# Reordering the opening of a fused transformer block: q,k,v by halves, weight rounding by chunks, loads in another order

### Which function is being tuned?

```python
def ada_rms(x, t, w, tw):
    n = x * rsqrt(mean(x ** 2, axis=-1) + 1e-6)
    return n * (w * (1.0 + t @ tw.T))[:, None, :]

h = ada_rms(x, cond, ln1_w, ln1_tw)
q, k, v = h @ Wq.T, h @ Wk.T, h @ Wv.T        # 8 heads of 32; k and v have one head
q, k = rope(q, pos), rope(k, pos)
ctx = softmax(q @ k.T / sqrt(32)) @ v         # within each sequence of 32
x = x + ctx @ Wo.T
h = ada_rms(x, cond, ln2_w, ln2_tw)
out = x + (silu(h @ Wg.T) * (h @ Wu.T)) @ Wd.T  # inner width 1024
```

### What was edited?

TensorE: the q,k,v of tiles (2,0) and (3,0) are split into their two accumulating matmuls, with other work between them; the scale matmuls of norm 2 are split in two; `context(0,0)` goes ahead of `turn_probs(0,1)`. ScalarE: gate weights are rounded one chunk at a time, the chunks spread between other steps; `copy_probT(0,0)` goes ahead of `exps(0,1)`; the copies of group 3's q,k,v go into the loop. VectorE: the first tile's `turn_b` leaves the scale out and `join` puts it in; group 1's steps are reordered. GpSimd: `modulate_x(2)` goes ahead of `power_1`, and three `low_gu` instead of two go ahead of `power_2`. Loads: x by groups, in another order.

```diff
@@ -148,8 +148,8 @@
 
 
         in_small, in_pos, in_pa, in_wqkv, in_pb = (sem(n) for n in ("in_small", "in_pos", "in_pa", "in_wqkv", "in_pb"))
-        in_xt = [sem(f"in_xt{n}") for n in range(3)]
-        in_xk = [sem(f"in_xk{n}") for n in range(2)]
+        in_xt = [sem(f"in_xt{n}") for n in range(GROUPS)]
+        in_xk = [sem(f"in_xk{n}") for n in range(GROUPS - 1)]
         in_wgu = [sem(f"in_wgu{n}") for n in range(4)]
         in_wd = [sem(f"in_wd{n}") for n in range(2)]
         out_done = sem("out_done")
@@ -196,15 +196,17 @@
             sp.dma_start(wqkv[:, :, :], w_qkv).then_inc(in_wqkv, 16)
             sp.wait_ge(in_pa, 16)
             sp.dma_start(xt[:, 1], xT[:, 1]).then_inc(in_xt[1], 16)
-            sp.dma_start(xk[:, 0:2 * CT, :], x_tok[:, 0:2 * CT]).then_inc(in_xk[0], 16)
+            sp.dma_start(xk[:, CT:2 * CT, :], x_tok[:, CT:2 * CT]).then_inc(in_xk[1], 16)
+            sp.dma_start(xt[:, 2], xT[:, 2]).then_inc(in_xt[2], 16)
             sp.dma_start(pb[:, :], pack_b).then_inc(in_pb, 16)
-            sp.dma_start(xt[:, 2:GROUPS], xT[:, 2:GROUPS]).then_inc(in_xt[2], 16)
+            sp.dma_start(xt[:, 3], xT[:, 3]).then_inc(in_xt[3], 16)
             sp.dma_start(wgu[:, 0:2, :], w_gu[:, 0:2]).then_inc(in_wgu[0], 16)
+            sp.dma_start(xk[:, 0:CT, :], x_tok[:, 0:CT]).then_inc(in_xk[0], 16)
             for n in range(1, 4):
                 sp.dma_start(wgu[:, 2 * n:2 * n + 2, :], w_gu[:, 2 * n:2 * n + 2]).then_inc(in_wgu[n], 16)
             for n in range(2):
                 sp.dma_start(wd[:, 4 * n:4 * n + 4, :], w_d[:, 4 * n:4 * n + 4]).then_inc(in_wd[n], 16)
-            sp.dma_start(xk[:, 2 * CT:TILES, :], x_tok[:, 2 * CT:TILES]).then_inc(in_xk[1], 16)
+            sp.dma_start(xk[:, 2 * CT:TILES, :], x_tok[:, 2 * CT:TILES]).then_inc(in_xk[2], 16)
             for g in range(GROUPS - 1):
                 sp.wait_ge(final_ready, CT * (g + 1))
                 sp.dma_start(out_v[:, bass.ds(g * CT, CT), :], xk[:, bass.ds(g * CT, CT), :]).then_inc(out_done, 16)
@@ -291,17 +293,18 @@
                 for _ in range(n):
                     pe.matmul(ps_d[:, 0:HIDDEN], dense[:, 0:P], dense[:, :], start=True, stop=True)
 
-            def norm_scale(n):
+            def norm_scale(n, f0, f1):
 
 
                 w, loaded, bank = ((tw1, in_pa, ps_t[:, :]), (tw2, in_pb, ring(1)))[n]
                 pe.wait_ge(loaded, 16)
-                for f in range(KH):
+                for f in range(f0, f1):
                     for k in range(KH):
                         mm = pe.matmul(bank[:, span(f, 1, WIDE)], w[:, k, span(f, 1, P)],
                                        pa[:, A_COND + k * BATCH:A_COND + k * BATCH + WIDE],
                                        start=(k == 0), stop=(k == KH - 1))
-                mm.then_inc(mod_ps, 1)
+                if f1 == KH:
+                    mm.then_inc(mod_ps, 1)
 
             def sum_squares(c):
 
@@ -312,8 +315,16 @@
                 mm.then_inc(ssT_ready, 1)
 
             def qkv(g, c):
-
-
+                qkv_part(g, c, 0)
+                qkv_part(g, c, 1)
+
+            def qkv_part(g, c, k):
+
+
+                if k:
+                    pe.matmul(bank_qkv(g, c), hx[:, g, k, span(c, 1, P)], wqkv[:, k, :],
+                              start=False, stop=True).then_inc(qkv_ready, 1)
+                    return
                 if g == 0:
                     pe.wait_ge(hx_ready[0], c + 1)
                     pe.wait_ge(in_wqkv, 16)
@@ -326,10 +337,7 @@
                     pe.wait_ge(mod_ready[1], 1)
                 if g == 3:
                     pe.wait_ge(ctxn_ready, c + 1)
-                for k in range(KH):
-                    mm = pe.matmul(bank_qkv(g, c), hx[:, g, k, span(c, 1, P)], wqkv[:, k, :],
-                                   start=(k == 0), stop=(k == KH - 1))
-                mm.then_inc(qkv_ready, 1)
+                pe.matmul(bank_qkv(g, c), hx[:, g, k, span(c, 1, P)], wqkv[:, k, :], start=True, stop=False)
 
             def scores(g, c0, n):
                 if g:
@@ -397,7 +405,7 @@
             def gate_up(g, m):
                 pe.wait_ge(h2_hi, CT * (g + 1))
                 if g == 0:
-                    pe.wait_ge(wgu_hi, m // 2 + 1)
+                    pe.wait_ge(wgu_hi, m + 1)
                     pe.wait_ge(wgu_lo, m + 1)
                 n = g * CHUNKS + m
                 if n < CT:
@@ -430,7 +438,7 @@
 
             pe.wait_ge(dense_ready, 1)
             busy(12)
-            norm_scale(0)
+            norm_scale(0, 0, KH)
             busy(5)
             sum_squares(0)
             qkv(0, 0)
@@ -440,17 +448,20 @@
             scores(0, 0, 1)
             qkv(1, 1)
             scores(0, 1, 1)
-            norm_scale(1)
+            norm_scale(1, 0, 1)
             turn_probs(0, 0, 1)
+            norm_scale(1, 1, KH)
+            context(0, 0, 1)
             turn_probs(0, 1, 1)
-            context(0, 0, 1)
+            qkv_part(2, 0, 0)
             context(0, 1, 1)
-            qkv(2, 0)
             project(0, 0, 1)
+            qkv_part(2, 0, 1)
             project(0, 1, 1)
             qkv(2, 1)
-            qkv(3, 0)
+            qkv_part(3, 0, 0)
             turn_x(0, 0, 1)
+            qkv_part(3, 0, 1)
             turn_x(0, 1, 1)
             qkv(3, 1)
 
@@ -542,17 +553,21 @@
             def turn_b(g, c):
 
                 t = g * CT + c
-                dve.wait_ge(rstd1_ready, t + 1)
                 dve.wait_ge(sin_ready, 2)
                 dve.wait_ge(qkv_ready, t + 1)
+                if t:
+                    dve.wait_ge(rstd1_ready, t + 1)
                 if g:
                     dve.wait_ge(qk_ready, CT * (g - 1) + c + 1)
                 q, b = halves(bank_qkv(g, c)[:, 0:QK]), halves(rot_b[:, c, :])
                 for half in range(2):
                     to, frm = span(half, 1, HALF), span(1 - half, 1, HALF)
-                    ins = dve.scalar_tensor_tensor(out=b[:, :, to], in0=q[:, :, frm], scalar=rstd1[:, t:t + 1],
-                                                   in1=sin[:, half, t, :].unsqueeze(1).broadcast_to([P, HEADS + 1, HALF]),
-                                                   op0=ALU.mult, op1=ALU.mult)
+                    turn = sin[:, half, t, :].unsqueeze(1).broadcast_to([P, HEADS + 1, HALF])
+                    if t:
+                        ins = dve.scalar_tensor_tensor(out=b[:, :, to], in0=q[:, :, frm], scalar=rstd1[:, t:t + 1],
+                                                       in1=turn, op0=ALU.mult, op1=ALU.mult)
+                    else:
+                        ins = dve.tensor_tensor(b[:, :, to], q[:, :, frm], turn, ALU.mult)
                 ins.then_inc(rotb_ready, 1)
 
             def turn_a(g, c):
@@ -573,7 +589,12 @@
                 dve.wait_ge(rot_ready, done(g, c, 1))
                 if (g, c) == (0, 1):
                     dve.wait_ge(rotb1_ready, 1)
-                dve.tensor_tensor(qk_rot[:, c, :], bank_qkv(g, c)[:, 0:QK], rot_b[:, c, :], ALU.add).then_inc(qk_ready, 1)
+                a, b = bank_qkv(g, c)[:, 0:QK], rot_b[:, c, :]
+                if (g, c) == (0, 0):
+                    dve.scalar_tensor_tensor(out=qk_rot[:, c, :], in0=b, scalar=rstd1[:, 0:1], in1=a, op0=ALU.mult,
+                                             op1=ALU.add).then_inc(qk_ready, 1)
+                else:
+                    dve.tensor_tensor(qk_rot[:, c, :], a, b, ALU.add).then_inc(qk_ready, 1)
 
             def turn_tile(g, c):
 
@@ -769,25 +790,24 @@
             take_max(0, 1, 1)
             take_below(0, 1, 1)
             turn_b(1, 0)
-            turn_a(1, 0)
             for c in range(CT):
                 invert(0, c, 1)
                 normalise(0, c, 1)
                 turn_ctx(0, c, 1)
-            join(1, 0)
             add_attention(0, 0)
+            turn_a(1, 0)
             add_attention(0, 1)
-            turn_tile(1, 0)
-            spread_k_tile(1, 0)
             turn_b(1, 1)
             turn_a(1, 1)
-            join(1, 1)
+            join(1, 0)
             modulate_x2(0, 0, 1)
             modulate_x2(0, 1, 1)
             low_x2(0, 0, 1)
             low_x2(0, 1, 1)
-            turn_tile(1, 1)
-            spread_k_tile(1, 1)
+            join(1, 1)
+            for c in range(CT):
+                turn_tile(1, c)
+                spread_k_tile(1, c)
             for g in range(GROUPS - 1):
                 a, b = g + 1, g + 2
                 gated(g, 0)
@@ -867,7 +887,7 @@
 
             def squares_1(g):
 
-                act.wait_ge(in_xk[g // 2], 16)
+                act.wait_ge(in_xk[min(g, 2)], 16)
                 for c in range(CT):
                     t = g * CT + c
                     act.activation(sq1[:, c, :], xk[:, t, :], ACT.Square, scale=float(HIDDEN) ** -0.5,
@@ -950,9 +970,9 @@
                     act.wait_ge(down_ready, CT * g)
                 act.activation(hf_h[:, m], hf[:, m], ACT.Copy).then_inc(hf_hi, 1)
 
-            def high_gu(n):
```

(34 more changed lines are left out.)

### What did one profiled run look like?

How to read it: one execution, slowest core, us unless ns; L and a number is a source line. 1 busy time by engine, 2 the same in 40 slices (tenths; PEclk the granted TensorE clock), 3 DMA queues, 4 the chain that set the end, 5 groups by cost and what they waited for, 6 DMA issues and landing times.

```text
span 107.1 us, 2359 instructions
## 1 busy us (share of the span) xinstructions
PE 102.3 (96%) x761; PEld 95.4 (89%) x761; DVE 72.7 (68%) x175; ACT 53.1 (50%) x141; POOL 51.8 (48%) x73
## 2 busy tenths in 40 slices
PE   5999789999999999999999999999999999999990
PEld 3876578769999999999999999999999999999990
DVE  1379779895876993698999837899954446556311
ACT  3155859997886246225762452346425524444300
POOL 1027494999999885205257351052523400555500
PEclk9999999999999999999999999999999999999999
DMA  2979999700000000000020000000200000200011
GB/s 61 280 196 317 422 418 421 294 18 0 0 3 0 6 0 0 0 0 6 0 101 0 0 0 9 0 0 0 98 6 0 0 0 0 101 6 0 0 49 49
DMA packets 3419, 7.66 MB, mean 72 GB/s; under 512 B 592, under 2 KB 1616, under 8 KB 3408
## 3 DMA queue, kind: packets, MB, share of 16 engines
q1 hardware_dynamic: 3120, 7.25, 18.4%
q10 hardware_dynamic: 288, 0.27, 1.1%
HBM read 6.47 MB, written 1.05 MB: 70 GB/s over the span
## 4 chain that ended last, share of the span: by engine, by line
PE 88%; DVE 7%; issue 2%; ACT 1%; DVEq 0%
PE ps_gu L412 43%; PE ps_a L375 4%; PE ps_a L283 4%; PE ps_a L285 4%; PE ps_d L283 4%; PE ps_d L284 4%; PE ps_a L284 4%; PE ps_d L285 4%; PE ps_s L385 3%; PE ps_d L292 3%; PE ps_t L385 2%; PE ps_s L342 2%; PE ps_t L301 2%; PE ps_s L348 2%; PE ps_t L394 1%
## 5 line engine op out<-in xcount | busy, mean ns | idle before, releaser
L1066 POOL TENSOR_TENSOR hf_l<-hf,hf_h 128x256 fp32r<-128x256 f32 x32 | 25.2, 790 | 38.7 <-ACT hf_h L951 38.7
L412 PE MATMUL ps_gu<-h_h,wgu_h 128*128 128x256 f32 x128 | 27.1, 293 | 0.0
L412 PE MATMUL ps_gu<-h_l,wgu_h 128*128 128x256 f32 x128 | 25.6, 282 | 0.0
L412 PE MATMUL ps_gu<-h_h,wgu_l 128*128 128x256 f32 x128 | 25.6, 281 | 0.0
L944 ACT ACTIVATE th<-ps_gu 128x256 f32<-128x256 f32 x32 | 12.2, 382 | 22.0 <-PE ps_gu L412 21.7
L412 PEld LDWEIGHTS ps_gu<-h_h,wgu_h 128*128 128x128 f32 x128 | 20.0, 189 | 0.8 <-ACT h_h L922 0.6
L728 DVE SCALAR_TENSOR_TENSOR sg<-th,ps_gu 128x256 f32<-128x256 f32 x32 | 13.3, 416 | 10.8 <-ACT th L944 10.6
L412 PEld LDWEIGHTS ps_gu<-h_h,wgu_l 128*128 128x128 f32 x128 | 19.7, 188 | 0.0
L412 PEld LDWEIGHTS ps_gu<-h_l,wgu_h 128*128 128x128 f32 x128 | 19.6, 188 | 0.0
L951 ACT ACTIVATE hf_h<-hf 128x256 fp32r<-128x256 f32 x32 | 13.2, 412 | 9.5 <-DVE hf L737 9.5
L737 DVE TENSOR_TENSOR hf<-sg,ps_gu 128x256 f32<-128x256 f32 x32 | 13.4, 419 | 0.9
(11 more groups left out here) (151 smaller groups left out, 184.5 us busy)
## 6 DMA issues: line engine op xcount, KB each, us to landing
wgu<-in_w_gu SPq DMA_DIRECT2D x4, 512.0 KB, 9.4
xk<-in_x_tok SPq DMA_DIRECT2D x2, 512.0 KB, 10.2
wd<-in_w_d SPq DMA_DIRECT2D x2, 512.0 KB, 10.8
out_x<-xk SPq DMA_DIRECT2D x3, 256.0 KB, 2.2
pb<-in_pack_b SPq DMA_DIRECT2D x1, 576.0 KB, 7.3
xt<-in_xT SPq DMA_DIRECT2D x1, 512.0 KB, 8.1
wqkv<-in_w_qkv SPq DMA_DIRECT2D x1, 320.0 KB, 4.8
pa<-in_pack_a SPq DMA_DIRECT2D x1, 288.0 KB, 3.0
```

The source lines that it names most:

```text
L412: mm = pe.matmul(ps_gu[:, n % RING, part, :], w[:, m, span(part * KH + k, 1, P)], h[:, k, :], start=(step == 0 and k == 0), stop=(step == ...
L1066: pool.tensor_tensor(hf_l[:, m], hf[:, m], hf_h[:, m].bitcast(F32), ALU.subtract).then_inc(hf_lo, 1)
```

### How long did it take before?

| what | us |
|---|---|
| time, median of 3 runs (lowest, highest) | 108.79 (108.61, 109.77) |
| the profiled execution's own time | 108.88 |
| its span in the profile | 107.1 |
| first gate matmul starts (timeline) | 23.28 |
| TensorE busy | 102.3 (96%) |
| VectorE, ScalarE, GpSimd busy | 72.7, 53.1, 51.8 |

### What was expected?

TensorE was taken to bound the kernel from 23.3 us on; 0.45 us for the norm's powers plus 0.25, less 0.1 from the opening, moved the first gate matmul from 23.28 to about 23.9: 109.4 us, range 108.3 to 110.3.

### Did it help?

Run time went up by 1.4%.

The changed kernel took 110.53 us (median of 6, 109.92 to 111.45) against 108.94 us before, measured beside it (108.61 to 109.77). The ratio is 1.0145, with a 95% interval of 1.0076 to 1.0213: slower, by 0.8 to 2.1%. Measured again with more executions on both sides the ratio was 1.0070 (1.0021 to 1.0118). Executions more than 1.5% above the fastest of the same kernel are left out of every ratio, so a ratio need not equal that of two medians.

What follows compares the result with a forecast made beforehand.

Steps and rivals of the forecast that it cites:

- the queue: Ahead of the second norm: longer waiting work on TensorE, ScalarE and GpSimd makes the norm's powers end 0.45 us later.
- TensorE bounds the kernel from 23.3 us on: From the first gate matmul: TensorE is busy for all 16.70 us of the stretch that follows, which the change leaves alone.
- The second half of q,k,v of tile (2,0) ends at about 18.3: Behind the first projection: ScalarE's copy (0.44 us) and rounding (0.50) follow until 19.3; powers end at about 21.6, 0.45 later.
- ScalarE's next roundings, and the second half of group 3's first q,k,v between the two transposes: Around the second norm: roundings between its steps and some 0.5 us of q,k,v between transposes add about 0.25 us.
- about 0.1 us at the first rotation: In the opening: the first rotation no longer waits for its scale, which wins about 0.1 us.
- some 0.3 us of TensorE's wait before the probabilities: Before the second head-group's probabilities: TensorE's short wait can be won, some 0.3 us by the chain of waits.
- the later moves: After the first gate matmul: group 3's copies and group 1's turns land where TensorE's queue is full; nothing expected.
- the term for the opening: Start of the kernel: the gain at the first rotation takes 0.1 us off the sum of 0.45 and 0.25.

### Why was the prediction wrong in its range and right about the queue?

**The main cause.** The change makes the kernel slower (110.53 us against 108.94, ratio 1.0145; measured again, 1.0070) because the first gate matmul comes 0.63 us later after group 0's second scores (the score matmuls of its second tile, behind the start-up loads): 11.02 to 11.03 us in all three profiles of the changed opening, 10.39 to 10.40 in all three of the kernel before, whatever the start and the order of the first loads. The second half of q,k,v of tile (2,0) stood behind the first projection; ScalarE waited 1.25 us for it and then rounded one gate chunk ahead of the squares of the norm and one between them, and GpSimd put the subtraction for a third chunk's low part ahead of the powers that the second norm needs. With those orders and the places of ScalarE's copies put back, and all the rest of the change left in, the stretch was 10.40 us and the kernel took 109.47 us beside 109.55 for the kernel before, ratio 0.9989 (0.9954 to 1.0024).

**TensorE bounds the kernel from 23.3 us on, so the time is the start of the first gate matmul plus work that the change leaves alone.** Held but for a small rest: from there to the end the profiles show 83.8 us before and 83.9 to 84.1 after.

**The second half of q,k,v of tile (2,0) ends at about 18.3, ScalarE's copy waits for it, the third low part runs from 19.3 to 20.5, the powers end 0.45 us later than before.** Held as a chain. With the late start of 1.41 us taken off, the second half ended at 18.34 us, the third low part ran from 19.41 to 20.68 and the powers ended at 21.70, 0.57 us later. The term was 0.1 us short: rounding one chunk took 0.62 us where a quarter of 2.01, 0.50, had been put down.

**ScalarE's next roundings, and the second half of group 3's first q,k,v between the two transposes, add 0.25 us.** Too much. From the start of the powers to the first gate matmul it took 3.27 us, against 3.22 before: 0.05 us. The two mis-sizings nearly cancel: 0.70 us was forecast for the stretch and 0.63 measured. That the stretch came out so close is in part luck.

**What can be won is about 0.1 us at the first rotation and some 0.3 us of TensorE's wait before the probabilities.** The first is 0.03 to 0.10 us where nothing else was late: from the first q,k,v matmul to the first scores it took 3.89 us (10.40 less 6.51, in the second profile of the changed kernel) against 3.92 before (10.55 less 6.63) and 3.99 in the kernel before with the new loads. The second, which the sum left out, was won and lost again: the attention output's second projection came 0.25 us earlier, but ScalarE was still rounding when its result was there.

**Nothing comes from the later moves.** A small miss. From the first gate matmul to the start of the last addition of the output it took 81.43 to 81.52 us in the three profiles of the changed kernel and 81.22 to 81.26 in three of the kernel before: 0.2 to 0.3 us more. ScalarE now copies group 3's q,k,v inside the loop, and group 1's transposed probabilities are copied later: the copy starts 9.44 us after the first gate matmul (34.76) where it started 8.97 us after it (32.25). With the copies, the roundings and TensorE's order all put back it was 81.30 us, with TensorE's order alone put back 81.52; which points to ScalarE's or GpSimd's order. Which of their moves it is was not tried.

**The step that failed** is the term for the opening, "less 0.1": all that stands ahead of the second scores was taken as fixed but for that gain, so that 0.6 us on 108.8 gave 109.4, with 110.3 as the upper end. The median came to 110.53 us. In the profiled execution the start was not 0.1 us early but 1.41 us late, by the landing of a 4 KB load (in use at 5.43 instead of 4.11) and a VectorE modulation that ran beside GpSimd's (1.22 us instead of 0.43). That execution was the slowest of its six (111.45 us; their spans were 108.1 to 109.5, median 108.6), so the median has less of it. The same program measured again started at 12.74, 0.15 us ahead of the old kernel's first profile, as the old kernel with the new loads did too, and its ratio was 1.0070. What the change itself costs is 0.63 us in the stretch and 0.2 to 0.3 behind it, some 0.8 to 0.9 us or 0.7 to 0.9%; 0.8% lies in both measured intervals (1.0076 to 1.0213 and 1.0021 to 1.0118), at the low end of the first, and the median spans of the second measurement, 108.35 and 107.6 us, differ by 0.75. By itself that would have stayed inside the range. The range should have carried the scatter from execution to execution; the old kernel's first three times (108.61 to 109.77) already showed 1.2 us of it. Why the first six executions fell to the late side while those of the kernel before beside them did not can't be told from one profile, and stays open.

### What carries over to other kernels?

Filling gaps of an in-order engine is free only if what fills them neither waits nor stands ahead of a critical step: here a copy that waited 1.25 us for a half-finished product, with two roundings and a low part behind it, held up the norm on ScalarE and on GpSimd. Work taken off that path must still be done: with three roundings put off until after the norm, and the third low part behind its powers, the first gate matmul came 1.1 us earlier, and the low parts that depend on them then kept GpSimd in arrears for so long that 2 us were lost behind it. Compare two traces from a shared event behind the start-up loads, not from zero; here that split the first gate matmul's 2.04 us of delay into 1.41 that a second profile of the same program did not show and 0.63 that it showed again. Take the spans of all executions beside the profile: one profile can be of a late one.

### What did the runs show of the hardware?

The landing of the first loads moved from execution to execution, and with the order of issue. The positions (4 KB), second in their queue, landed between 2.9 and 4.2 us after issue in six profiles with that order. Put first, they landed in 1.6 us in three profiles, and the 288 KB pack, now behind them, landed 4.2 to 4.4 us after issue instead of 2.9 to 3.0. The kernel before got 2.5% slower by that move. The Trainium skill, DMA: Bandwidth & Descriptors, section "Anatomy of one DMA — SWDGE (gpsimd) path", puts the fixed part of a DMA that GpSimd issues at about 2.0 us; an estimate for 4 KB by that page would be 2.0 us. The loads here are issued by SyncE and took 1.6 to 4.2 us, so no run here tests that figure.

A VectorE multiply of two operands in SBUF (128x256) took 0.43 us alone and 1.22 us when it started 0.10 us after GpSimd's multiply (128x512, 1.04 us); GpSimd's took no longer for it. In the kernel with the orders put back VectorE's started first (7.35) and kept its 0.43 us, and GpSimd's (7.48) took 1.21 us instead of 1.05. The Trainium skill, GPSIMD Engine Reference, section "Specifications", says that GpSimd's SBUF interfaces are shared with VectorE, with contention for VectorE instructions that have two SBUF inputs. The traces agree: 1.22 against 0.43 us for VectorE's multiply.

With the positions loaded first, eight matmuls of 128x96 took 2.02 us after 1.68 us of waiting in the kernel before and 1.13 us after 1.52 us in the changed one, and the five bf16 matmuls behind them 1.27 against 0.71 us, with the granted clock at 1.00 in both records. What made the difference is not shown.
